# Expert products of a transformer tower: split fp32r against tiled 32-bit products

## What was changed

The split into two fp32r parts goes, for rows and weights alike, with its VectorE work and semaphores. The turn in becomes ordinary products of the loaded chunk with the identity, once for each half of the partitions, so that the turned rows lie there twice. The first weights lie with one half of F on partitions 0 to 63 and the other on 64 to 127, and the two products of hidden use one half of the array's rows each, in 32 bits. The two products of result write one half of the partitions each, and the turn out multiplies by two stacked identities, which adds the halves. The bias of the second half is zero. The weights of the first two experts are loaded ahead of the chunks.

```diff
...
@@ -228,16 +229,14 @@
 
         
         p32_rest = p32[:, 2:4, :].rearrange("p c w -> p (c w)")
-        xmhl = p32_rest[:, 0:8 * D].rearrange("p (a t d) -> p a t d", a=4, t=2)
         ym = p32_rest[:, 8 * D:(8 + 4 * XR) * D].rearrange("p (c a d) -> p c a d", c=XR, a=4)
         yscr = att[:]
         xs32 = xn[:, 0, :, :].rearrange("p n d -> p (n d)")
-        w1s = xs32[:, 0:F]
-        w2s = xs32[:, F:F + 2 * FC * D].rearrange("p (t f d) -> p t f d", t=2, f=FC)
-        w1p = sb("w1p", [P, 2, 2, F], F32R)
+        w1s = xs32[:, 0:2 * P].rearrange("p (t m) -> p t m", t=2)
+        w2s = xs32[:, 2 * P:2 * P + 2 * FC * D].rearrange("p (t f d) -> p t f d", t=2, f=FC)
+        xmT = xs32[:, 512:1536].rearrange("p (c s) -> p c s", c=2)
         bad = lg[:].rearrange("p (a n) e -> p a (n e)", a=4).bitcast(I32)
-        xmT = xT[:, 0, 0, 0:1024].rearrange("p (c s) -> p c s", c=2)
-        yT = (oT[0:D, :], y32[0:D, :])
+        yT = (oT, y32)
         hid = p32[:, 0:2, :].rearrange("p c (f s) -> p c f s", f=FC)
 
 
...
@@ -458,18 +456,16 @@
 
             def load_weights(e):
 
-                sp.wait_ge(w_free, e + 1)
-                for low in range(2):
-                    sp.dma_start(w1s[D * low:D * (low + 1), :], w1[e]).then_inc(w_in, 16)
-                sp.dma_start(w2s[:, e % 2, :, :], w2[e].rearrange("(f p) d -> p f d", p=P)).then_inc(w_in, 16)
+                for f in range(FC):
+                    sp.dma_start(w1s[D * f:D * (f + 1), e % 2, :], w1[e, :, f * P:(f + 1) * P]).then_inc(w_in[e % 2], 16)
+                sp.dma_start(w2s[:, e % 2, :, :], w2[e].rearrange("(f p) d -> p f d", p=P)).then_inc(w_in[e % 2], 16)
 
             load_weights(0)
+            load_weights(1)
             for q in range(KT):
                 sp.wait_ge(put_done[q], 16 * QN * B)
             for k in range(CHUNKS):
-                if k == XR:
-                    load_weights(1)
-                elif k % CH == 0 and k > XR:
+                if k % CH == 0 and k > XR:
                     load_weights(k // CH)
 
                 sp.wait_ge(ym_ready, k + 1)
@@ -836,28 +832,27 @@
             stream(start, group, finish)
 
             def turn_in(k):
-                pe.wait_ge(xmhl_ready, k + 1)
+                pe.wait_ge(xm_in[k % XR], (k // XR + 1) * 16)
                 for i in range(4):
-                    mm = pe.transpose(ps_sa[:, 4 + k % 2, i * P:(i + 1) * P],
-                                      xmhl[:, i, :, :].rearrange("p t d -> p (t d)"), ident[:])
+                    for rows in HALVES:
+                        mm = pe.matmul(ps_sa[rows, 4 + k % 2, i * P:(i + 1) * P], xm[:, k % XR, i, 0:D], ident[:],
+                                       start=True, stop=True)
                 mm.then_inc(xmT_full, 1)
 
             def hidden(k):
                 if k % CH == 0:
-                    pe.wait_ge(w_ready, k // CH + 1)
+                    pe.wait_ge(w_in[k // CH % 2], 48 * (k // CH // 2 + 1))
                 pe.wait_ge(xmT_ready, k + 1)
-                for f in range(FC):
-                    for part in range(2):
-                        mm = pe.matmul(ps_sa[:, 2 * (k % 2) + f, :], w1p[:, k // CH % 2, part, f * P:(f + 1) * P],
-                                       xmT[:, k % 2, :], start=(part == 0), stop=(part == 1))
-                    mm.then_inc(hid_full, 1)
+                for f, rows in enumerate(HALVES):
+                    pe.matmul(ps_sa[:, 2 * (k % 2) + f, :], w1s[rows, k // CH % 2, :], xmT[rows, k % 2, :],
+                              start=True, stop=True).then_inc(hid_full, 1)
 
             def result(k):
                 pe.wait_ge(hid_a, k + 1)
                 pe.wait_ge(hid_b, k + 1)
-                for f in range(FC):
-                    mm = pe.matmul(ps_o[0:D, :], w2s[:, k // CH % 2, f, :], hid[:, k % 2, f, :],
-                                   start=(f == 0), stop=(f == 1))
+                for f, rows in enumerate(HALVES):
+                    mm = pe.matmul(ps_o[rows, :], w2s[:, k // CH % 2, f, :], hid[:, k % 2, f, :],
+                                   start=True, stop=True)
                 mm.then_inc(yT_full, 1)
 
             def turn_out(k):
...
@@ -998,7 +994,7 @@
                     act.wait_ge(yT_full, k - 1)
                 act.activation(hid[:, k % 2, 0, :], ps_sa[:, 2 * (k % 2), :], ACT.Relu, bias=b1c[:, e, 0:1]).then_inc(hid_a, 1)
                 act.wait_ge(yT_full, k + 1)
-                act.activation(yT[k % 2], ps_o[0:D, :], ACT.Identity, bias=b2c[:, e:e + 1]).then_inc(yT_ready, 1)
+                act.activation(yT[k % 2][:], ps_o[:], ACT.Identity, bias=b2c[:, e:e + 1]).then_inc(yT_ready, 1)
 
         @block.vector
         def _(dve):
...
@@ -1050,6 +1046,7 @@
                 dve.scalar_tensor_tensor(out=sel[:], in0=ident[:, 0:1], scalar=-1.0, in1=ident[:, 64:65],
                                          op0=ALU.mult, op1=ALU.subtract)
                 dve.tensor_copy(identr[:], ident[:])
+                dve.tensor_tensor(ident2[:], ident[:, 0:D], ident[:, D:P], ALU.add)
                 dve.tensor_copy(woT[:], ps_o[0:D, 2 * D:3 * D])
                 for i, v in enumerate((bq2, bk2)):
                     for c in (0, D):
@@ -1488,15 +1485,6 @@
 
             order = Order(dve, s_dve4, 0)
 
-            def parts(k):
-                dve.wait_ge(xm_in[k % XR], (k // XR + 1) * 16)
-                if k >= 1:
-
-                    dve.wait_ge(xmT_full, k)
-                order.then(dve.tensor_copy(xmhl[:, :, 0, :].bitcast(F32R), xm[:, k % XR, :, 0:D]))
-                dve.tensor_tensor(xmhl[:, :, 1, :].bitcast(F32R), xm[:, k % XR, :, 0:D], xmhl[:, :, 0, :],
-                                  ALU.subtract).then_inc(xmhl_ready, 1)
-
             def to_add(k):
 
                 rows = ym[:, k % XR, :, :]
@@ -1515,27 +1503,11 @@
                 order.then(dve.copy_predicated(out=rows, mask=bad, data=yscr))
                 dve.tensor_tensor(rows, rows, xm[:, k % XR, :, D + 2:ROW], ALU.add).then_inc(ym_ready, 1)
 
-            def weights(e):
-
-                dve.wait_ge(w_in, (e + 1) * 48)
-                order.then(dve.tensor_copy(w1p[:, e % 2, 0, :], w1s))
-                order.then(dve.tensor_tensor(w1p[:, e % 2, 1, :], w1s, w1p[:, e % 2, 0, :].bitcast(F32), ALU.subtract))
-                dve.sem_inc(w_free, 1)
-                dve.sem_inc(w_ready, 1)
-
-            weights(0)
-            parts(0)
-            parts(1)
             for k in range(CHUNKS):
                 e = k // CH
-                if k % CH == CH - 2 and e + 1 < E:
-
-                    weights(e + 1)
                 dve.wait_ge(hid_full, (k + 1) * 2)
                 dve.tensor_scalar(hid[:, k % 2, 1, :], ps_sa[:, 2 * (k % 2) + 1, :], b1c[:, e, 1:2], 0.0,
                                   ALU.add, ALU.max).then_inc(hid_b, 1)
-                if k + 2 < CHUNKS:
-                    parts(k + 2)
                 if k >= 1:
                     to_add(k - 1)
             to_add(CHUNKS - 1)
```

More of the change, by code:

```diff
@@ L179, in tower @@
         b1c = sb("b1c", [P, E, FC])
-        b2c = sb("b2c", [D, E])
+        b2c = sb("b2c", [P, E])
+        ident2 = sb("ident2", [P, D])
         xh = sb("xh", [P, RH + 2, WW])
@@ L297, in tower @@
         put_done = [sem(f"put_done{q}") for q in range(KT)]
-        w_in = sem("w_in")
-        w_free = sem("w_free")
-        w_ready = sem("w_ready")
+        w_in = [sem(f"w_in{i}") for i in range(2)]
+        b2_clear = sem("b2_clear")
         xm_in = [sem(f"xm_in{i}") for i in range(XR)]
         xmT_full = sem("xmT_full")
-        xmhl_ready = sem("xmhl_ready")
         xmT_ready = sem("xmT_ready")
@@ L440, in _ @@
             sp.dma_start(b1c[:], b1.rearrange("e (f p) -> p e f", p=P)).then_inc(late_in, 16)
-            sp.dma_start(b2c[:], b2.rearrange("e d -> d e")).then_inc(late_in, 16)
+            sp.wait_ge(b2_clear, 1)
+            sp.dma_start(b2c[0:D, :], b2.rearrange("e d -> d e")).then_inc(late_in, 16)
             sp.wait_ge(made, 4)
@@ L867, in turn_out @@
                 for i in range(4):
-                    mm = pe.transpose(ps_m[:, i * D:(i + 1) * D], yT[k % 2][:, i * P:(i + 1) * P], ident[0:D, 0:D])
+                    mm = pe.matmul(ps_m[:, i * D:(i + 1) * D], yT[k % 2][:, i * P:(i + 1) * P], ident2[:],
+                                   start=True, stop=True)
                 mm.then_inc(ym_full, 1)
@@ L1010, in _ @@
             dve.sem_inc(ym_read, XR)
-            dve.sem_inc(w_free, 1)
+            dve.memset(b2c[D:P, :], 0.0).then_inc(b2_clear, 1)
             dve.sem_inc(ym_free, XR)
```

## The program it belongs to

```python
buf = jnp.zeros((E, C, D)).at[idx, pos_safe].set(x, mode='drop')      # E=8, C=2560, D=64
hmid = jax.nn.relu(jnp.einsum('ecd,edf->ecf', buf, w1) + b1[:, None, :])   # F=256
ybuf = jnp.einsum('ecf,efd->ecd', hmid, w2) + b2[:, None, :]
y_tok = ybuf[idx, pos_g] * (prb * kept)[:, None]
y = jnp.nan_to_num(y_tok, nan=0.0, posinf=10000.0, neginf=-10000.0)
h = h + y
```

## Where the time went without the edit

| What | Before |
| --- | --- |
| Median of three runs | 1746.4 us |
| Profiled execution's own time | 1743.87 us |
| Its span in the profile | 1742.1 us |
| TensorE busy over the span | 1503.0 us (86%) |
| VectorE busy | 1215.1 us (70%) |
| ScalarE busy | 691.7 us (40%) |
| GpSimd busy | 492.2 us (28%) |
| Issues of the scatter (line 581), 160 | 165.3 us |

### One profiled run, no edit

One profiled execution on the slowest core, in us unless ns is written; L12 is line 12 of the kernel. 1 busy time (PEld: TensorE's weight loads), 2 busy tenths in 40 slices (PEclk: granted clock), 3 DMA queues, 4 the chain that ended last, 5 costly groups with the idle time before them and its releaser, 6 DMA issues. The chain is left out here.

```text
span 1742.1 us, 21922 instructions
## 1 busy us (share of the span) xinstructions
PE 1503.0 (86%) x8011; PEld 683.6 (39%) x8011; DVE 1215.1 (70%) x1878; ACT 691.7 (40%) x779; POOL 492.2 (28%) x454
## 2 busy tenths in 40 slices
PE   4369999999999999999999999999999991388771
PEld 1134444444444444444444434444444341143330
DVE  5977788866777788667877877676667613298772
ACT  0024444453444444534444455344444441133330
POOL 2502222101024441010333501006000003477776
PEclk9559999999999999989999999899999995699996
DMA  8100000100000011000000000000000001123220
GB/s 297 49 1 1 1 1 1 50 1 1 25 7 12 10 32 42 0 1 25 8 7 7 15 1 1 1 25 27 1 1 1 1 1 41 57 74 86 72 70 3
DMA packets 26613, 45.90 MB, mean 26 GB/s; under 512 B 13280, under 2 KB 14773, under 8 KB 24972
## 3 DMA queue, kind: packets, MB, share of 16 engines
q1 hardware_dynamic: 17056, 35.71, 6.7%
q0 software_dynamic: 9216, 8.78, 1.7%
q10 hardware_dynamic: 236, 0.01, 0.0%
HBM read 20.87 MB, written 28.61 MB: 28 GB/s over the span
## 5 line engine op out<-in xcount | busy, mean ns | idle before, releaser
L1212 DVE TENSOR_REDUCE mx<-ps_sa 128x2 f32<-128x1024 f32 x512 | 621.6, 1223 | 257.0 <-PE ps_sa L632 241.5
L962 ACT ACTIVATE p<-ps_sa 128x1024 f32<-128x1024 f32 x512 | 523.9, 1023 | 664.4 <-PE ps_sa L801 661.6
L720 PE MATMUL ps_o<-p,xn 128*64 128x512 f32 x2048 | 559.5, 625 | 0.5 <-ACT oT L923 0.3
L503 POOL DMA_INDIRECT slots_x<-xw,put_at x128 | 129.1, 1009 | 518.5 <-DVE put_at L1315 485.5
L793 PE MATMUL ps_sa<-q,xT 64*128 64x512 f32 x1024 | 254.7, 493 | 15.1 <-ACT p L962 13.4
L632 PE MATMUL ps_sa<-xT,q 64*128 64x512 f32 x1024 | 217.3, 420 | 15.3 <-DVE mx L1212 15.2
L793 PEld LDWEIGHTS ps_sa<-q,xT 64*128 64x128 f32 x1024 | 96.4, 185 | 290.2 <-ACT p L962 257.1
L801 PE MATMUL ps_sa<-q,xT 64*128 64x512 f32 x1024 | 207.9, 402 | 0.0
L795 PE MATMUL ps_sa<-q,xT 64*128 64x512 f32 x1024 | 204.9, 396 | 0.0
L581 POOL DMA_INDIRECT out<-p,add_at x160 | 165.3, 1033 | 67.6 <-issue 45.1
L720 PEld LDWEIGHTS ps_o<-p,xn 128*64 128x64 f32 x2048 | 102.4, 136 | 185.5 <-issue 177.9
(11 more groups left out here) (173 smaller groups left out, 1275.7 us busy)
## 6 DMA issues: line engine op xcount, KB each, us to landing
slots_x<-h SPq DMA_DIRECT2D x16, 650.0 KB, 7.9
xm<-slots_x SPq DMA_DIRECT2D x40, 260.0 KB, 2.7
xh<-in_x SPq DMA_DIRECT2D x8, 528.0 KB
xc<-in_x SPq DMA_DIRECT2D x8, 512.0 KB
out<-h SPq DMA_DIRECT2D x4, 1024.0 KB, 3.8
out<-p,add_at POOLq DMA_INDIRECT x160, 2.2
slots_x<-xw,put_at POOLq DMA_INDIRECT x128, 2.2
xn<-in_L_ffn_w SPq DMA_DIRECT2D x24, 64.0 KB
```

Of the source, the lines that this page charges most:

```text
L503: pool.indirect_dma_start(slots_x, bass.IndirectOffsetOnAxis(ap=at, axis=0), rows, None, bounds_check=E * CAP - 1, oob_is_err=False).then_ ...
L720: mm = pe.matmul(ps_o[D * i:D * (i + 1), :], xn[:, t // G % 2, 2 * j + i, :], p32[:, j % R32, i * 512:(i + 1) * 512], start=(j == 0), stop ...
L962: act.activation(p32[:, j % R32, :], ps_s[:, 2 * (j % SB):2 * (j % SB) + 2, :], ACT.Exp, scale=SCALE).then_inc(p_ready, 1)
L1212: dve.tensor_reduce(mx[:, a % QT, 2 * (a // QT):2 * (a // QT) + 2], a_pair(base + p), AX.X, ALU.max).then_inc(a_used, 2)
```

## A guess before measuring

The prediction took GpSimd's 160 scatter issues to bound the expert stage, with VectorE and TensorE savings off the path except ahead of the first issue. Its terms summed to about -1 us; it forecast 1745.5 us, range 1741 to 1753.

## Measured

New time over old: 0.9961, so close to no change.

The changed kernel takes 1739.47 us (median of 8 runs, 1735.04 to 1741.63) against 1745.51 us before (8 runs, 1743.41 to 1749.22). The ratio is 0.9961, with a 95% interval of 0.9946 to 0.9975: faster by 0.4%. The prediction had been 1745.5 us, 1741 to 1753.

What follows compares the result with a forecast made beforehand.

Steps and rivals of the forecast that it cites:

- the opening: Expert stage ahead of the first scatter issue: split work saved against slow opening turns, start moving by -2.5 to +2.5 us.
- the shorter issues: GpSimd's scatter issues in the expert stage: fewer VectorE operations beside them may shorten some, 0 to 3 us together.
- GpSimd bounds the stage and never starves after its first issue: Expert stage: 160 scattering issues set the pace, 1.34 us per issue and 5.35 us per chunk of four.
- The split's 0.8 us on loaded rows: Opening, ahead of the first issue: the split falls away, -0.8 us.
- The split ahead of the first finished rows: Opening, ahead of the first issue: a later split before the first rows are finished goes, -0.7 us.
- The 3 us feared for each turn: Opening turns in after 50 us of idle: sixteen slow instructions could cost up to 3 us; two turns in the chain.
- TensorE would need about 5.0 us per chunk, just under GpSimd: TensorE per chunk: hidden and result 1.1 us each, turn in 1.85, turn out 0.95; must stay under 5.35 us.
- The other side, TensorE at 5.6 us per chunk and 1757 us: Turn-in tiles do not overlap, so TensorE overtakes GpSimd as bound, ending at about 1757 us; chance of slower 0.27.

## Afterwards

### Why the prediction was wrong

The measured 1739.47 us lies 6.0 us below the 1745.5 us predicted and below the range. The main cause of the gain is GpSimd's scatter: its 160 issues are the bound of the expert stage, and fewer of them are held at their start by VectorE operations between SBUF operands. An issue alone takes 0.98 us; I call it held when it takes 1.00 us or more. Before, 59 and 57 issues were held in two profiles, and all issues together took 8.6 and 9.1 us over 0.98 us each; after, it was 41 and 44 issues and 5.4 and 5.8 us. From the first issue to the last it takes 209.4 and 209.9 us in two profiles of the changed kernel, 212.8 and 213.2 us in two of before: some 3.4 us. The rest is the opening ahead of the first issue, 18.3 and 18.4 us against 20.1 and 21.7. Together that is 4.8 to 7.1 us by pairs of the four profiles, and 6.0 us by the medians. The steps that failed are two terms of the sum, both mis-sized: the shorter issues, entered at some 1 us and measured at 3.4 us, and the opening, entered at nothing and measured at 1.7 to 3.5 us. With the old split put back as work whose result nobody reads, at its old places and with TensorE left tiled, the scatter took 215.6 us and the kernel 1743.2 us, so neither the tiling nor the earlier weight loads shortened the scatter.

Step by step:

- *GpSimd bounds the stage and never starves after its first issue.* Right, before and after: every gap between issues is 0.30 or 0.31 us. For this reason 31.6 us less VectorE work moved the time by only 6 us.
- *Fewer VectorE operations beside GpSimd may shorten some issues, 0 to 3 us together.* The mechanism was right and the size too small: this is the first step that failed. The term was entered at a fraction of its range, since the sum came out at -1 us; it measured -3.4 us. The issues' mean in the kernel before could have told more. An issue that meets no VectorE work takes 0.98 us, so 160 of a mean of 1033 ns carry 8.5 us that VectorE can give back. In the timeline of the kernel before, 20 of the held issues, 2.7 us, belong to operations of the split itself, and these go with it.
- *The opening, from the loaded rows to the first issue, moves by -2.5 to +2.5 us.* This term was put at zero and measured -1.7 us from the first pair of profiles, up to -3.5 us between the extremes of the four: the second step that failed. The split's 0.8 us on loaded rows did go, but the two opening turns, at a granted clock of 0.55, take 3.47 us against 3.14 us of the old turns with a split between them (0.50), so the first product by the first weights begins only 0.2 us earlier. The largest part of the gain, 0.9 us, was not in the sum at all: this product met the full clock (1.00, 1.13 us) where the old one had run at 0.50 (2.05 us). At 1.00 the old product takes 1.18 us, so the tiles themselves are worth 0.05 us there. From VectorE's half of the first chunk to that of the second another 0.4 us is gained. The split ahead of the first finished rows gave 0.25 us, where 0.7 was counted. The 3 us feared for each turn was 1.7 us. Of the 1.8 us more between the extremes, 1.6 us are the clock again: in a second profile of the kernel before, the first product by the second weights ran at a granted 0.54 and took 3.50 us instead of 1.90.
- *TensorE would need about 5.0 us per chunk, just under GpSimd.* Right as to which engine bounds, too high as to size. In the opening, where nothing holds TensorE back but its own chain, VectorE's halves of two successive chunks lie 3.98 us apart (1513.78 and 1517.76), with all four parts of a chunk between them. The turn in of 16 instructions takes 1.05 us at full clock, where 1.85 was estimated; the products by the first weights, 1.13, and by the second, 1.08 us, are as estimated, the turn out is 1.10 for 0.95.
- *The other side, TensorE at 5.6 us per chunk and 1757 us.* It did not come: a chunk took TensorE the same 3.98 us, and the turn in 1.05 us of them.

The Trainium skill, page "SBUF — State Buffer", section "SBUF: two separate sides", says that VectorE and GpSimd share one pair of SBUF ports as an exclusive lock and not as a split of the bandwidth. A VectorE operation takes it in a two-port mode, or, against a GpSimd operation that reads SBUF, with two SBUF inputs; descriptors made on GpSimd wait for an operation in a two-port mode. This case's traces agree that a VectorE operation can hold up GpSimd, and here additions and subtractions of two SBUF operands do it to an issue as well: under the addition of the residual at 1561.38 us in the changed kernel an issue takes 1.17 us. A held issue takes 0.98 us plus what is left of the VectorE operation beyond the first 0.11 to 0.17 us of the issue, and no issue that began under an operation from PSUM with more than 0.2 us to run took over 0.99 us. The same page of the Trainium skill also has the pair held for the whole instruction by whichever starts first. That the traces do not bear out for an issue: a predicated copy between SBUF operands that began at 1564.51 us, inside an issue of the changed kernel, took its usual 0.45 us.

What stays open: where VectorE's sequence meets the issues follows from the pace of both engines, and I can count it in a trace but not foretell it. Dead work between SBUF operands at another place, ahead of VectorE's half of the hidden values, held 12 issues and yet left the kernel at 1737.4 us, no slower than without it, because the others then met the issues less often. The 3.4 us are therefore the effect of this sequence at this pace, and no price per operation. The 1.5 us by which the stage began earlier in the first profile of the changed kernel belong to no part of the change that was shown: a second profile of the same kernel began it 5.4 us later. That the change itself brings TensorE's full clock earlier in the opening fits the eight profiles taken: both of the kernel before have the first product at a granted 0.50, five of the six with tiled products at 1.00 and one at 0.69. It was not tested apart, so this part of the gain may be chance.

### What to carry to other kernels

Where GpSimd's issues are the bound, read the length of one that runs with VectorE idle and compare the mean: the difference times the count is what VectorE can give back, although VectorE is off the path. Look in the timeline which operations run at the starts of the long ones, and take out or move those between SBUF operands first; operations that read PSUM did not hold an issue here. Then price the opening chain apart, instruction by instruction and at the clock that its first instructions get (the first product here took 2.05 us at a granted 0.50 and 1.18 at 1.00), since it is the one place of such a stage where TensorE's time counts in full.

### What the runs showed of the hardware

- Only the beginning of an indirect DMA's issue on GpSimd was sensitive. An operation between SBUF operands that had begun more than 0.05 us ahead of the issue, and had more than 0.15 us to run, held it until it ended (up to 1.23 us instead of 0.98). One that began less than 0.05 us ahead did not; at 0.05 us, to the rounding of the timeline, both are found. At 1669.58 us in the changed kernel the issue takes 0.98 us, and the operation, begun at 1669.53, is itself lengthened to 0.50 us from a mean of 0.43. In the eight traces all 354 issues of 1.00 us or more began under an operation between SBUF operands, and no issue that began with VectorE idle took over 0.99 us. Operations that begin further into an issue leave it alone: the issue at 1564.14 us in the changed kernel takes 0.99 us with a predicated copy at 1564.51 and an addition at 1565.00.
- In seven traces (all but the second profile of before), 132 issues began under a VectorE operation that reads PSUM, with one SBUF operand or none beside it, and that ran on for more than 0.2 us; they took 0.97 to 0.99 us.
- Adding 0.75 us of VectorE work from PSUM per chunk to a stage bound by GpSimd did not lengthen it: the scatter took 207.4 us instead of 209.4 and 209.9 us.
- Some 6 us after the end of an idle stretch of 50 us, the same four 32-bit instructions ran once at the full and once almost wholly at the lower clock, 1.90 and 3.50 us, in two profiles of one kernel. That alone moved the first scatter issue by 1.6 us.
